# Evening out TensorE's work ahead of the last ranges of a two-sided small network

### Which function is being tuned?

```python
w = einsum('bf,of->bo', wfts, ft_w) + ft_b      # wfts 1024 x 5120, ft_w 4 x 5120
b = einsum('bf,of->bo', bfts, ft_w) + ft_b
acc = stm * concatenate([w, b], 1) + (1 - stm) * concatenate([b, w], 1)
l1_x = clip(acc, 0, 1)
l2_x = clip(einsum('bi,oi->bo', l1_x, l1_w) + l1_b, 0, 1)
y = einsum('bi,oi->bo', l2_x, l2_w) + l2_b       # 1024 x 1
```

### What was edited?

The second half's first range (blocks 0 to 29) is now one product over all eight tiles, so `SPREAD` for tiles 0 to 3 covers only blocks 30 to 79. The last 32 blocks of the first half are kept back and run in four parts, each behind a piece of the second half (`KEPT`). The early start on six tiles (`AHEAD`) is gone; in its place a loop runs products over five tiles into a bank whose contents are overwritten later (`WARM`). The early pass works on a 32 x 128 layout instead of 128 x 32: its sums run as one product per side ahead of the fourth range, its first layer ahead of the fifth, its second layer behind the last tiles' sums.

```diff
-SPREAD = ((0, 20), (20, 20), (40, 20), (60, 10), (70, 10))
-STEPS = (*((FIRST_PIECES - 1 + i, first, blocks, 0, HALF_T) for i, (first, blocks) in enumerate(SPREAD)),
+KEPT = ((1, 48, 8), (3, 56, 8), (4, 64, 8), (5, 72, 8))
+SPREAD = ((30, 15), (45, 15), (60, 10), (70, 10))
+STEPS = (*((FIRST_PIECES + i, first, blocks, 0, HALF_T) for i, (first, blocks) in enumerate(SPREAD)),
+         (FIRST_PIECES + HALF_T, *RANGES[0], 0, TILES),
          *((FIRST_PIECES + (i + 1) * HALF_T, first, blocks, HALF_T, HALF_T)
-           for i, (first, blocks) in enumerate(RANGES)))
+           for i, (first, blocks) in enumerate(RANGES) if i > 0))
-AHEAD_B, AHEAD_T = 24, 6
+WARM, WARM_T = 24, 5
...
+            def add_groups_first(side):
+                return nc.tensor.matmul(p_x1[0][0:Q, 0:N // 2], cols[:, C_SEL:C_SEL + Q], mixed[side][:, 0:N // 2],
+                                        start=side == 0, stop=side == 1)
...
-            pe.wait_ge(tiles_turned, AHEAD_T)
-            multiply(0, 0, AHEAD_B, 0, AHEAD_T)
+            pe.wait_ge(tiles_turned, WARM_T)
+            with pe.Fori(0, WARM):
+                for j in range(2):
+                    nc.tensor.matmul(p_y[1][j * Q:(j + 1) * Q, 0:WARM_T * Q],
+                                     w_diag[:, j].rearrange("p q s o -> p (q s o)"),
+                                     raw[0][:, 0:WARM_T, j * Q:(j + 1) * Q], start=True, stop=True)
             pe.wait_ge(tiles_turned, TILES)
-            multiply(0, AHEAD_B, HALF_B // 2 - AHEAD_B)
-            multiply(0, 0, AHEAD_B, AHEAD_T, TILES - AHEAD_T)
+            multiply(0, 0, HALF_B // 2)
             pe.wait_ge(tiles_turned, TILES + 1)
-            multiply(0, HALF_B // 2, HALF_B // 2).then_inc(unit_done, 1)
+            multiply(0, HALF_B // 2, KEPT[0][1] - HALF_B // 2)
+            for pieces, first, blocks in KEPT:
+                pe.wait_ge(tail_turned, pieces)
+                multiply(0, first, blocks)
+            pe.wait_ge(cols_ready, 1)
+            pe.wait_ge(w_mixed, 1)
+            add_groups(0)
+            pe.wait_ge(l1_ready, 1)
+            pe.wait_ge(l2_ready, 1)
+            add_l1_bias_first()
             for i, (pieces, *part) in enumerate(STEPS):
                 if i == X1_FIRST:
-                    ...
-                    add_groups(0, 0, start=True)
-                    add_groups(0, 1, stop=True).then_inc(x1_first_sum, 1)
-                    add_groups(1, 0, start=True)
-                    pe.wait_ge(l1_ready, 1)
-                    add_l1_bias(0)
+                    pe.wait_ge(first_mixed, 1)
+                    add_groups_first(0)
+                    add_groups_first(1).then_inc(x1_first_sum, 1)
                 if i == X2_FIRST:
                     pe.wait_ge(x1_first_ready, 1)
-                    layer1(0).then_inc(x2_first_sum, 1)
-                if i == Y_FIRST:
-                    ...
-                    layer2(0).then_inc(y_first_sum, 1)
+                    layer1_first().then_inc(x2_first_sum, 1)
...
             pe.wait_ge(b_mixed, 1)
-            add_groups(1, 1, stop=True).then_inc(x1_sum, 1)
+            add_groups(1).then_inc(x1_sum, 1)
+            pe.wait_ge(x2_first_ready, 1)
+            layer2_first().then_inc(y_first_sum, 1)
             pe.wait_ge(x1_ready, 1)
-            layer1(1).then_inc(x2_sum, 1)
+            layer1().then_inc(x2_sum, 1)
```

More of the change, by code:

```diff
@@ L34 @@
 FIRST_PIECES = 2 * HALF_T - 1
-SPREAD = ((0, 20), (20, 20), (40, 20), (60, 10), (70, 10))
-STEPS = (*((FIRST_PIECES - 1 + i, first, blocks, 0, HALF_T) for i, (first, blocks) in enumerate(SPREAD)),
+KEPT = ((1, 48, 8), (3, 56, 8), (4, 64, 8), (5, 72, 8))
+SPREAD = ((30, 15), (45, 15), (60, 10), (70, 10))
+STEPS = (*((FIRST_PIECES + i, first, blocks, 0, HALF_T) for i, (first, blocks) in enumerate(SPREAD)),
+         (FIRST_PIECES + HALF_T, *RANGES[0], 0, TILES),
          *((FIRST_PIECES + (i + 1) * HALF_T, first, blocks, HALF_T, HALF_T)
-           for i, (first, blocks) in enumerate(RANGES)))
-FIRST_DONE = len(SPREAD) - 1
-X1_FIRST, X2_FIRST, Y_FIRST = range(FIRST_DONE + 2, FIRST_DONE + 5)
-AHEAD_B, AHEAD_T = 24, 6
+           for i, (first, blocks) in enumerate(RANGES) if i > 0))
+FIRST_DONE = len(SPREAD)
+X1_FIRST, X2_FIRST = FIRST_DONE + 3, FIRST_DONE + 4
+WARM, WARM_T = 24, 5
 W_SPLIT = 8
@@ L120, in evaluate @@
         b_sums = sb("b_sums", [P, N // 2])
[L121 to L126, removed]
+        x1_raw = sb("x1_raw", [Q, N // 2])
+        x2_raw = sb("x2_raw", [Q, N // 2])
+        y_raw = sb("y_raw", [NQ, N // 2])
+        x1 = [sb("x1_0", [Q, N // 2]), sb("x1_1", [P, GN])]
+        x2 = [sb("x2_0", [Q, N // 2]), sb("x2_1", [P, GN])]
+        y_out = [sb("y_out0", [NQ, N // 2]), sb("y_out1", [PAIRS, GN])]
         acc = [ps(f"acc{s}", [P, 512]) for s in range(SIDES)]
@@ L186, in evaluate @@
         halves = out.rearrange("(h b r) o -> h b (r o)", h=2, r=Q)
+        first_out = out.rearrange("(h t q r) o -> h q t (r o)", h=2, q=NQ, r=Q)[0]
         rows = [x[:].rearrange("p (t h) f -> p t (h f)", h=2) for x in raw]
@@ L245, in _ @@
             pool.wait_ge(y_first_copied, 1)
-            nc.gpsimd.tensor_scalar(y_out[0][:], y_raw[:], cols[0:PAIRS, C_L2B:C_L2B + 1], None,
+            nc.gpsimd.tensor_scalar(y_out[0][:], y_raw[:], cols[0:NQ, C_L2B:C_L2B + 1], None,
                                     ALU.add).then_inc(y_first_ready, 1)
@@ L275, in _ @@
             act.wait_ge(x1_first_sum, 1)
-            nc.scalar.copy(x1_raw[:], p_x1[0][:, 0:GN]).then_inc(x1_first_copied, 1)
+            nc.scalar.copy(x1_raw[:], p_x1[0][0:Q, 0:N // 2]).then_inc(x1_first_copied, 1)
             act.wait_ge(x2_first_sum, 1)
-            nc.scalar.copy(x2_raw[:], p_x2[0][:, 0:GN]).then_inc(x2_first_copied, 1)
+            nc.scalar.copy(x2_raw[:], p_x2[0][0:Q, 0:N // 2]).then_inc(x2_first_copied, 1)
             act.wait_ge(y_first_sum, 1)
-            nc.scalar.copy(y_raw[:], p_y[0][0:PAIRS, 0:GN]).then_inc(y_first_copied, 1)
+            nc.scalar.copy(y_raw[:], p_y[0][0:NQ, 0:N // 2]).then_inc(y_first_copied, 1)
             act.wait_ge(y_first_ready, 1)
-            act.dma_start(halves[0], y_out[0][:]).then_inc(first_stored, 16)
+            act.dma_start(first_out, y_out[0][:].rearrange("q (t r) -> q t r", r=Q)).then_inc(first_stored, 16)
         @block.vector
@@ L356, in _, with add_l1_bias_first @@
                                  start=True, stop=False)
[L358 to L362, removed]
+            def add_l1_bias_first():
+                nc.tensor.matmul(p_x2[0][0:Q, 0:N // 2], l1b_all[:, 0:NQ].rearrange("k a m -> k (a m)"),
+                                 one_row[:, 0:N // 2], start=True, stop=False)
+            nc.tensor.matmul(p_x2[1][:, 0:GN], l1b_all[:].rearrange("k a m -> k (a m)"), one_row[:, 0:GN],
+                             start=True, stop=False)
             def multiply_rows(group, half):
@@ L382, in multiply, with layer1_first, layer2_first, add_groups @@
                 return done
+            def add_groups_first(side):
+                return nc.tensor.matmul(p_x1[0][0:Q, 0:N // 2], cols[:, C_SEL:C_SEL + Q], mixed[side][:, 0:N // 2],
+                                        start=side == 0, stop=side == 1)
+            def layer1_first():
+                return nc.tensor.matmul(p_x2[0][0:Q, 0:N // 2], l1_diag[0:Q, 0:NQ].rearrange("p q h -> p (q h)"),
+                                        x1[0][:], start=False, stop=True)
+            def layer2_first():
+                return nc.tensor.matmul(p_y[0][0:NQ, 0:N // 2], l2_diag[0:Q, 0:NQ], x2[0][:], start=True, stop=True)
+            def add_groups(side):
+                for g in range(GROUPS):
+                    t = HALF_T + g
+                    last = nc.tensor.matmul(p_x1[1][g * Q:(g + 1) * Q, 0:GN], cols[:, C_SEL:C_SEL + Q],
+                                            mixed[side][:, t * Q:(t + 1) * Q], start=side == 0, stop=side == 1)
+                return last
+            def layer1():
+                for g in range(GROUPS):
+                    part = slice(g * Q, (g + 1) * Q)
+                    last = nc.tensor.matmul(
+                        p_x2[1][part, 0:GN],
+                        l1_diag[part, g * NQ:(g + 1) * NQ].rearrange("p q h -> p (q h)"), x1[1][part, :],
+                        start=False, stop=True)
+                return last
             pe.wait_ge(w_ready, 2 * NQ)
@@ L419, in _ @@
+            for pieces, first, blocks in KEPT:
[7 more added lines that the diff above has]
+            add_l1_bias_first()
             for i, (pieces, *part) in enumerate(STEPS):
                 if i == X1_FIRST:
-                    pe.wait_ge(w_mixed, 1)
                     pe.wait_ge(first_mixed, 1)
-                    pe.wait_ge(cols_ready, 1)
@@ L424, in _ @@
-                    pe.wait_ge(mix_ready, 2)
-                    add_groups(0, 0, start=True)
-                    add_groups(0, 1, stop=True).then_inc(x1_first_sum, 1)
-                    add_groups(1, 0, start=True)
```

(18 more changed lines are left out.)

### What does the profiler show before the change?

How to read it: one execution, slowest core, us unless ns; L and a number is a source line. 1 busy time by engine, 2 the same in 40 slices (tenths; PEclk the granted TensorE clock), 3 DMA queues, 4 the chain that set the end, 5 groups by cost and what they waited for, 6 DMA issues and landing times.

```text
span 109.7 us, 2657 instructions
## 1 busy us (share of the span) xinstructions
PE 52.9 (48%) x1236; PEld 44.6 (41%) x1236; DVE 91.7 (84%) x61; ACT 14.8 (13%) x20; POOL 8.1 (7%) x14
## 2 busy tenths in 40 slices
PE   0003920000039959000029995723989706998771
PEld 0004810000039958000029994702556305988550
DVE  0003599999999957989899999999999999999941
ACT  0404999900000000000000000010000000001000
POOL 8903000000000000000000000020000000001120
PEclk9999999999999999995555599679599985589999
DMA  3999999999999999999999999999999999999500
GB/s 71 388 432 466 418 426 455 418 440 448 388 455 426 431 440 396 446 418 411 422 422 418 417 429 420 426 417 429 412 412 411 412 406 405 397 396 387 166 4 1
DMA packets 6474, 42.20 MB, mean 385 GB/s; under 512 B 800, under 2 KB 2336, under 8 KB 4160
## 3 DMA queue, kind: packets, MB, share of 16 engines
q1 hardware_dynamic: 6368, 41.95, 92.4%
q10 hardware_dynamic: 96, 0.10, 0.3%
HBM read 42.04 MB, written 0.00 MB: 383 GB/s over the span
## 4 chain that ended last, share of the span: by engine, by line
DMA 53%; PE 25%; DVE 12%; SPq 4%; issue 3%; ACT 0%
DMA raw<-wfts 44%; PE acc L367 12%; PE acc L377 11%; DVE raw L304 9%; DMA raw<-bfts 9%; SPq L207 3%; DVE raw L313 3%; SPq L205 1%; PE p_x L403 0%; PE p_l1w L359 0%; PE p_x L410 0%; DVE mixed L327 0%; ACT b_sums L274 0%; PE p_y L417 0%; DVE y_out L335 0%
## 5 line engine op out<-in xcount | busy, mean ns | idle before, releaser
L313 DVE STREAM_TRANSPOSE raw<-raw 128x2560 f32<-128x2560 f32 x16 | 44.1, 2812 | 2.9 <-DMA raw<-wfts 2.9
L304 DVE STREAM_TRANSPOSE raw<-raw 128x2560 f32<-128x2560 f32 (+6 forms) x36 | 45.2, 1326 | 0.2 <-DMA raw<-bfts 0.2
L367 PE MATMUL acc<-raw,w_diag 128*32 128x128 f32 x640 | 23.9, 322 | 33.8 <-DVE raw L313 30.7
L367 PEld LDWEIGHTS acc<-raw,w_diag 128*32 128x32 f32 x640 | 22.4, 132 | 35.0 <-issue 21.2
L377 PE MATMUL acc<-raw,w_diag 128*32 128x128 f32 (+3 forms) x528 | 23.3, 339 | 10.0 <-DVE raw L304 8.9
L377 PEld LDWEIGHTS acc<-raw,w_diag 128*32 128x32 f32 x528 | 17.2, 127 | 15.8 <-DVE raw L304 10.5
L263 ACT COPY w_diag<-w_cols 32x640 f32<-32x640 f32 x8 | 10.4, 1349 | 0.2 <-DVE w_cols L288 0.2
L287 DVE COPY to_all<-small 32x128 f32<-32x128 f32 x1 | 0.2, 215 | 9.5 <-DMA small<-params 9.5
L272 ACT COPY w_sums<-acc 128x256 f32<-128x256 f32 x1 | 0.4, 372 | 49.9 <-PE acc L367 49.9
L342 PE MATMUL p_cols<-small,to_all 32*128 32x38 f32 x2 | 0.6, 402 | 9.9 <-DVE to_all L287 9.9
L236 POOL TENSOR_TENSOR mixed<-w_sums,mix 128x256 f32<-128x256 f32 x1 | 0.7, 724 | 62.0 <-ACT w_sums L272 62.0
(11 more groups left out here) (45 smaller groups left out, 14.4 us busy)
## 6 DMA issues: line engine op xcount, KB each, us to landing
raw<-wfts SPq DMA_DIRECT2D x7, 2560.0 KB, 30.7
raw<-bfts SPq DMA_DIRECT2D x9, 1280.0 KB, 21.1
raw<-bfts SPq DMA_DIRECT2D x6, 640.0 KB, 13.2
raw<-wfts SPq DMA_DIRECT2D x2, 1280.0 KB, 7.3
raw<-bfts SPq DMA_DIRECT2D x4, 480.0 KB, 16.7
raw<-bfts SPq DMA_DIRECT2D x4, 320.0 KB, 15.0
raw<-bfts SPq DMA_DIRECT2D x4, 240.0 KB, 12.2
raw<-bfts SPq DMA_DIRECT2D x4, 160.0 KB, 9.2
```

The source lines that it names most:

```text
L304: return nc.vector.transpose(part, part)
L313: nc.vector.transpose(part, part).then_inc(rows_turned, 1)
L367: done = nc.tensor.matmul(acc[0][j * Q:(j + 1) * Q, group * HALF_T * Q:(group + 1) * HALF_T * Q], w_diag[:, b].rearrange("p q s o -> p (q ...
```

### How long did it take before?

| what | before |
|---|---|
| time, median of 3 | 111.21 us (111.07 to 111.29) |
| the profiled execution | 111.53 us, its span 109.7 us |
| VectorE (DVE) busy | 91.7 us (84%) |
| PE matmul busy | 52.9 us (48%) |
| loads | 42.04 MB, 383 GB/s over the span |
| mean granted PE clock | 0.876 |

### What was predicted before the run?

VectorE bounds the kernel until 104.94 us; only the time behind it can be won. Cutting 0.97 us to 0.5 (0.36 plus about 0.15), with perhaps 0.05 lost, nets about 0.4: 110.8 us, range 110.2 to 111.6.

### Did it help?

Run time stayed within half a per cent, up by 0.5%.

The changed kernel took 111.78 us (median of 19 executions, 111.59 to 112.19) beside 111.15 us for the kernel before: a ratio of 1.005, 95% interval 1.004 to 1.006. The forecast was 110.8 us.

A forecast was written before the change was run, and what follows sets the result against it.

The forecast's parts named there:

- ten records: PE work left behind VectorE's last turn: 0.036 us a record, 0.36 us in all.
- 0.15 for filling: Added to the 0.36 us of PE records behind the last turn, giving 0.5 us in place of 0.97.
- its last product alone: The early pass's last product, behind the last range's records at the end: may cost 0.05 us.
- a stall behind the last turn: A PE stall like the earlier 0.73 us one, landing after VectorE's last turn: 111.5 us; slower in all 0.18.
- 0.97 us behind the last turn: Kernel before: mixing of the last sums starts at 105.91, after the turn ending at 104.94; to become 0.5 us.
- VectorE's busy time: VectorE's in-place turns, almost without idle time until 104.94 us: the change touches none of them.
- The clock: PE's clock, fallen from 0.99 to 0.50 by 90 to 94 us before: kept blocks and warming loop should hold 2.4 GHz.
- The eight-tile product: Second half's first range on PE: ready near 97.5, 60 records in 3.4 us, ending near 100.9 us.
- the two ranges behind it: PE's next two ranges after the first: 1.2 and 1.0 us, ending by 103.7 us.
- the fourth at 104.8: PE's fourth range of the second half: ends near 104.8 us, before VectorE's last turn ends at 104.94.
- PE really was no longer late: PE in the kernel before was behind, with 27 records still to run from 104.87 us; evener work should end that.

### Why was the prediction wrong?

**The main cause.** The change runs the small layers of the first four tiles (the early pass) in a 32 x 128 layout, and at the late place that it gives them their chain of small steps no longer fits ahead of the last range. The last range's product (five blocks, ten records of TensorE, PE) stands in PE's program behind the early pass's first layer, and so it started 0.49 us behind the end of VectorE's last in-place turn instead of right behind it: last turn 104.67 us, GpSimd's clip done at 104.77, first layer at 104.82, last range at 105.16. With everything else of the change kept, and at the same places in PE's program, the old 128 x 32 layout alone brought the time from 111.78 to 111.05 us, and the last sums were mixed 0.78 us behind the last turn instead of 1.15. With the old order of PE and the new early pass the kernel took 111.75 us. With the new order of PE, the old layout and the early pass one range earlier it took 111.10 us. The early pass makes the loss; the order of PE does not. It is the layout at this late place: whether the wide layout would be free one range earlier was not run.

**Why the layout is dear.** Both layouts hold the same 4096 values. The change puts them on 32 partitions in 128 columns and so replaces four small products by one. In the traces the clip on GpSimd rose from 0.32 to 0.63 us, the two sums on PE from 0.31 us (16 records of 32 columns, in four parts of the array) to 0.60 us (4 records of 128 columns in one part), the first layer from 0.26 to 0.40 us, ScalarE's copy from 0.19 to 0.26 us. From the start of the sums to the end of the first layer the chain took 2.06 us (103.16 to 105.22); in the old layout, one range earlier, it took 1.37 us (102.31 to 103.68). GpSimd's last step, another operation, took 0.60 us for 4 x 128 values, an eighth of the clip's; so the time went with the columns and hardly with the partitions. The Trainium skill, GPSIMD Engine Reference, section 3, describes GpSimd as eight cores of 16 lanes, with a cost per element in each core; twice the time for the same values on a quarter of the partitions agrees with that, with a fixed part beside the cost of the columns. The Trainium skill, TensorE: Matmul & The Clock Gate, part 3, says that matmuls at different positions of the array overlap; the 0.31 and 0.60 us agree with that.

**The step of the prediction that failed.** It let only ten records stand behind the last turn, 0.36 us plus 0.15 for filling, and priced the early pass at 0.05 us for its last product alone. The early pass's first layer, which stands ahead of those records in PE's program, and the copy and the clip that it waits for were put at nothing, without a reason. In their place the runs showed a wait of 0.49 us: from 104.67 to 105.16 PE waited for the clip and ran the first layer. In the kernel before the first layer stood two ranges further forward, and the last range did not wait for it. The one product that was priced cost nothing: from the mixing to the issue of the last store both kernels took 2.04 us. The prediction did name a stall behind the last turn as a way to 111.5 us, but expected it from a stall of PE's own and not from the change.

**The second step that failed: the room for a gain.** The prediction took 0.97 us behind the last turn, read from one trace, as what the kernel before does, and meant to cut it to 0.5. The runs show no such gain, whichever early pass goes with it: the new order of PE against the old took 111.10 against 111.15 us with the old early pass, and 111.78 against 111.75 with the new one. The traced execution of before had taken 111.53 us, 0.38 over the median. From the mixing to the span's end both kernels need 3.84 to 3.88 us in their traces (109.745 - 105.91 and 109.697 - 105.82). The median span of before, 109.3 to 109.4 us, then puts the mixing of an ordinary execution near 105.5, 0.8 us behind a last turn at 104.7 or so; this is an estimate, since no ordinary execution of before was traced, and the second trace, of another long one, shows 1.01. The floor was also higher than 0.5: with the old layout one range earlier, where the last turn itself released them, the ten records took 0.62 us and the two handovers 0.06 and 0.04, 0.72 in all. The 0.15 us for filling stood on no row.

**What was right.** VectorE's busy time did not move (91.7 and 91.6 us). The clock stayed at 1.00 from 78 us on. The eight-tile product was forecast to end at 100.9 and ended at 100.73; the two ranges behind it at 103.7 and ended at 103.32; the fourth at 104.8 and ended at 104.67. PE really was no longer late, until it waited for GpSimd.

**The sum, and what stays open.** Between the forecast of 110.8 us and the 111.78 measured lie 0.98 us: 0.25 is gain that was not to be had (111.05 with the old layout), 0.73 is the layout's. Of the 0.73, medians put 0.5 in the span (109.3 us with the old layout, 109.8 with the new) and 0.2 outside it. In the traces 0.37 us of the 0.5 is the wait behind the last turn (1.15 against 0.78 us); what is left is not assigned. Outside the span, time less span was 1.98 and 2.05 us (medians of 19 and 4 executions) for the changed kernel and 1.8 us for the kernel before. This part vanished when the warming loop was taken out (1.81 us), when the old layout was put back (1.80), and with the old order of PE (1.75); without the second layer of the first four tiles its four values spread from 1.79 to 2.10 us. So it appeared only where the warming loop and the new layout stood together. The trace shows nothing beyond the span, and its mechanism was not found. The second store, issued 0.03 us ahead of the last one, is not enough to make it: the kernel with the old order of PE had the same pair of stores and 1.75 us. That kernel's loss of 0.6 us lay wholly in its span (median 110.0 us of five executions), about 0.2 more than the wait explains; this is open too.

### What carries over to other kernels?

When a side job is put between the last pieces of the main one, in one engine's program, cost its whole chain across all engines in the new shape, and ask whether it ends before the piece behind it is released; a product that waits there holds back everything that follows in order. For small steps, keep the values spread over the partitions: here short products in four parts of the array and a clip on 32 columns (0.31 and 0.32 us) beat one tidy product per side and a clip on 128 (0.60 and 0.63 us). Before taking a gap from a single trace as the gain to be had, set that execution's own time against the median.

### What did the runs show of the hardware that was not expected?

Two copies of the same program, compared on one chip, differed by 0.17% (interval 0.07 to 0.28%), so at this size a median of ten executions does not resolve 0.2%. In the kernel before, the granted clock of an execution went with its length, though not strictly: of 45 executions in three sets, the 20 with a mean clock of 0.86 to 0.876 had a median span of 109.5 us and the 25 with 0.883 to 0.906 one of 109.3 us, but one at 0.904 took 109.6 us. And PE came back to 2.4 GHz without any warming: with the loop left out its clock stood at 0.50 until 82 us and was at 1.00 from 86 us on. It rose under the second input's first products, which started at 79.93 us at 1.2 GHz, before the kept blocks began. The loop was not needed for the end of the kernel.
